# The first attention of a transformer block rebuilt in the form of the second: float32r parts, heads in the two halves of the array, weighted sums between odd and even heads

### What does this kernel compute?

```python
def block(x):                                  # x: 8 x 1024 x 256, float32
    x = x + attn_a(layernorm(x))               # 16 query heads, 4 key/value heads, width 16
    x = x + ffn(layernorm(x))                  # 32 experts, top 1, capacity 320
    x = x + attn_b(layernorm(x))               # 16 heads, width 16, with biases
    x = x + ffn(layernorm(x))
    return x

def attn_a(x):                                 # q, k, v projected, k and v repeated for 4 heads each
    scores = einsum('bhqd,bhkd->bhqk', q / 4, k)
    dist = clip(pos_k - pos_q, -127, 127) + 127
    scores = scores + einsum('bhqd,kqd->bhqk', q / 4, E[dist])
    attn = softmax(scores, axis=-1)
    return einsum('bhqk,bhkd->bhqd', attn, v) @ Wo.T
```

### What does the change do?

The first attention now runs through the same function as the second. Its projection writes two float32r parts where it wrote three bf16 parts. Scores and maxima are taken with 48 (50) rows, even heads in one half of the array and odd heads in the other. The product with E takes two blocks of queries in two matmuls of 254 columns into one bank; one ScalarE copy takes both out, and GpSimd fills the 128 columns behind them. The far maximum of 640 or 768 columns is one VectorE instruction where it was two. Scores, E products and turned maxima share a ring of three banks, with an exponential for each head where it was one for two. The loop is gone. In both attentions the weighted sums of a window (512 columns, four heads) stand between the odd and the even heads' maxima; the second attention had them at the window's end, and the first had two sets of 256 columns. Stores of the results move from ScalarE's queue to SyncE's.

```diff
-        parts = sb("parts", [P, 4, 3, CHUNK], BF16) if A else sb("parts", [P, 4, 2, CHUNK], F32R)
+        parts = sb("parts", [P, 4, 2, CHUNK], F32R)
         full = sb("full", [P, 4, CHUNK])
-        rest = sb("rest", [P, 4, CHUNK]) if A else None
...
-                        nc.scalar.copy(part(m, rows, 0), full[0:rows, m, :]).then_inc(s["q1"], 1)
-                def second_parts(c, half, b):
-                    for m, (prod, rows, scale, col) in enumerate(tensors):
-                        act.wait_ge(s["r1"], M * c + (m + 1))
-                        nc.scalar.copy(part(m, rows, 1), rest[0:rows, m, :]).then_inc(s["q2"], 1)
-                chunks(act, [(1, root), (0, first_parts), (1, copy)] + ([(0, second_parts)] if A else []))
+                        nc.scalar.copy(parts[0:rows, m, 0, :], full[0:rows, m, :]).then_inc(s["q1"], 1)
+                chunks(act, [(1, root), (0, first_parts), (1, copy)])
...
+WIN = KT
+WINDOWS = UNITS * WIN
+K2 = 3 * HD
+K2M = K2 + 2
+NREL2 = NREL - 1
+HEADS = (0, 2, 1, 3)
+LEAD_MAX = 13
+LEAD_REL = 20
+LEAD_TURN = 5
+BANDS = 3
+BIASES = 8
+def windows(stages):
+    for k in range(-3 * WIN - 1, WINDOWS + 2 * WIN):
+        for ahead, every, step in stages:
+            if 0 <= k + ahead < WINDOWS and (k + ahead) % every == 0:
+                step(k + ahead)
+def ring_places(A):
+    found = {}
+    def put(*what):
+        found[what] = len(found)
+    windows(([(LEAD_REL, 1, lambda g: put("r", g))] if A else [])
+            + [(0, 1, lambda g: put("s", g, 0)), (0, 1, lambda g: put("s", g, 1)),
+               (0, 1, lambda g: put("s", g, 2)), (0, 1, lambda g: put("s", g, 3)),
+               (LEAD_TURN, WIN, lambda g: put("t", g // WIN))])
+    return found
...
+        if A:
+            mpart = sb("mpart", [P, 2, HG * 4, 2])
+            rel = sb("rel", [P, NREL2], F32R)
+            relsb = sb("relsb", [P, 4, 2, REL])
+            bias = sb("bias", [P, BIASES, 2, 3 * P])
+            near = sb("near", [P, BANDS, HG, 4, 3 * P])
+            relative_parts(nc, emb, rel, identF)
         pE = psum("pE", [P, 3, HALF])
         pM = psum("pM", [P, 2, 2, HALF])
         pO = psum("pO", [P, HALF])
@@ -991,6 +555,21 @@
...
+                        wait(pe, s["pe_free"], at_ring["s", g, n] - 2)
+                        out = pE[:, at_ring["s", g, n] % 3, :]
+                        keys = ks[row:row + K2M, (u // 2) % 3]
+                        if not A:
+                            nc.tensor.matmul(out, keys[:, h // 2, w * P:(w + 1) * P], qs[row:row + K2M, u % BODY, h // 2, :],
+                                             start=True, stop=True).then_inc(s["pe_full"], 1)
+                            return
+                        left = [b for b in range(4) if 4 * qh + b >= w + 2]
+                        right = [b for b in range(4) if 4 * qh + b <= w - 2]
+                        for v, blocks in ((0, left), (1, right)):
+                            if blocks:
+                                cols = slice(blocks[0] * P, (blocks[-1] + 1) * P)
+                                last = nc.tensor.matmul(out[:, cols], keys[:, v, w * P:(w + 1) * P],
+                                                        qs[row:row + K2M, u % BODY, h // 2, cols], start=True, stop=True)
+                        if len(left) + len(right) == 4:
+                            last.then_inc(s["pe_full"], 1)
+                    return step
+                def near_scores(n):
+                    def step(g):
+                        u, w, (_, _, qh) = place(g)
+                        blocks = [b for b in range(4) if abs(w - 4 * qh - b) <= 1]
+                        if w == 0 and n == 0:
+                            pe.wait_ge(s["band_ready"], 2 * (u + 1))
+                        for b in blocks:
+                            r = w - 4 * qh - b
+                            last = nc.tensor.transpose(pE[:, at_ring["s", g, n] % 3, b * P:(b + 1) * P],
+                                                       near[:, u % BANDS, HEADS[n], b, (r + 1) * P:(r + 2) * P], identF[:, :])
+                        if blocks:
+                            last.then_inc(s["pe_full"], 1)
                     return step
...
+                            wait(pe, s["max_free"], reduced(u, h, qb) - 2)
+                        query = qs[row:row + K2, u % BODY, h // 2, qb * P:(qb + 1) * P]
+                        keys = ks[row:row + K2, (u // 2) % 3]
+                        if not A:
+                            last = nc.tensor.matmul(pM[:, odd, half, :], query, keys[:, h // 2, half * HALF:(half + 1) * HALF],
+                                                    start=True, stop=True)
+                        else:
+                            q = 4 * qh + qb
+                            runs, col = [], 0
+                            for v, first, n in ((0, 0, q - 1), (1, q + 2, KT - q - 2)):
+                                while n > 0:
+                                    m = min(n, 4 - col % 4)
+                                    runs.append((col, v, first, m))
+                                    col, first, n = col + m, first + m, n - m
+                            runs.append((col, 0, q + window(q)[0], len(window(q))))
+                            for c, v, first, m in runs:
+                                if c // 4 == half:
+                                    last = nc.tensor.matmul(pM[:, odd, half, (c % 4) * P:(c % 4 + m) * P], query,
+                                                            keys[:, v, first * P:(first + m) * P], start=True, stop=True)
                         if half == 1:
                             last.then_inc(s["max_full"], 1)
                     return step
+                def relative(g):
+                    u, h, qb = of_relative(g)
+                    row = 64 * (h % 2)
+                    if g % WIN == 0:
+                        pe.wait_ge(s["qs_in"][u % BODY], 96 * (u // BODY + 1))
+                    wait(pe, s["pe_free"], at_ring["r", g] - 2)
+                    for k in range(2):
+                        last = nc.tensor.matmul(pE[:, at_ring["r", g] % 3, k * NREL2:(k + 1) * NREL2],
+                                                qs[row:row + K2, u % BODY, h // 2, (qb + k) * P:(qb + k + 1) * P],
+                                                rel[row:row + K2, :], start=True, stop=True)
+                    last.then_inc(s["pe_full"], 1)
...
-                windows([(0, 1, scores(0)), (LEAD_MAX, 1, maximum(1, 0)), (0, 1, scores(1)), (LEAD_MAX, 1, maximum(1, 1)),
-                         (0, 1, scores(2)), (LEAD_MAX, 1, maximum(0, 0)), (0, 1, scores(3)), (LEAD_MAX, 1, maximum(0, 1)),
-                         (-1, 1, weigh), (WIN - TURN_AT + 1, WIN, turn_max)])
+                windows(([(LEAD_REL, 1, relative)] if A else [])
+                        + [(0, 1, scores(0)), (LEAD_MAX, 1, maximum(1, 0)), (0, 1, scores(1)), (LEAD_MAX, 1, maximum(1, 1))]
+                        + ([(0, 1, near_scores(0)), (0, 1, near_scores(1))] if A else [])
+                        + [(-1, 1, weigh),
+                           (0, 1, scores(2)), (LEAD_MAX, 1, maximum(0, 0)), (0, 1, scores(3)), (LEAD_MAX, 1, maximum(0, 1))]
+                        + ([(0, 1, near_scores(2)), (0, 1, near_scores(3))] if A else [])
+                        + [(LEAD_TURN, WIN, turn_max)])
...
-                        nc.vector.reduce_max(nm[:, u % 2, at:at + 1], pM[:, odd, :, :].rearrange("p a k -> p (a k)"),
-                                             AX.X, negate=True).then_inc(s["max_free"], 1)
+                        h = 2 * (w // 4) + odd
+                        at = h * 4 + qb
+                        flat = pM[:, odd, :, :].rearrange("p a k -> p (a k)")
+                        dve.wait_ge(s["max_full"], reduced(u, h, qb))
+                        if not A:
+                            nc.vector.reduce_max(nm[:, u % 2, at:at + 1], flat, AX.X, negate=True).then_inc(s["max_free"], 1)
+                            continue
+                        blocks = window(4 * qh + qb)
+                        far, lo = (KT - len(blocks)) * P, (blocks[0] + 1) * P
+                        r = relative_of(u, h, qb)
+                        nc.vector.reduce_max(mpart[:, u % 2, at, 0:1], flat[:, 0:far], AX.X)
+                        dve.wait_ge(s["bias_in"][r % BIASES], 16 * (r // BIASES + 1))
+                        nc.vector.tensor_tensor_reduce(out=near[:, u % BANDS, h, qb, lo:lo + len(blocks) * P],
+                                                       in0=flat[:, far:T], in1=bias[:, r % BIASES, qb % 2, lo:lo + len(blocks) * P],
+                                                       scale=1.0, scalar=-3.0e38, op0=ALU.add, op1=ALU.max,
+                                                       accum_out=mpart[:, u % 2, at, 1:2]).then_inc(s["max_free"], 1)
...
+                def tail(g):
+                    pool.wait_ge(s["pe_free"], at_ring["r", g] + 1)
```

(123 more changed lines are left out.)

422 lines of the change are left out of this document (51 added, 371 removed).

### What does the profiler show before the change?

One profiled execution on the slowest core, in us unless ns is written; L12 is line 12 of the kernel. 1 busy time (PEld: TensorE's weight loads), 2 busy tenths in 40 slices (PEclk: granted clock), 3 DMA queues, 4 the chain that ended last, 5 costly groups with the idle time before them and its releaser, 6 DMA issues. The chain is left out here.

```text
span 5539.1 us, 100547 instructions
## 1 busy us (share of the span) xinstructions
PE 4637.8 (84%) x30890; PEld 2387.2 (43%) x30890; DVE 3749.9 (68%) x7712; ACT 2962.4 (53%) x4812; POOL 1305.8 (24%) x1214
## 2 busy tenths in 40 slices
PE   7589888888888888889568967899999999956692
PEld 4334444444444444444455644333333333335461
DVE  5567666666676766666571267899999999858222
ACT  3357666666666666666111112588888888810110
POOL 2223223222223223222260056000000000037204
PEclk8779999999999999999779989799999999977796
DMA  6677666666666666665435557222222222132455
GB/s 178 193 221 206 190 191 200 190 193 193 199 197 198 194 198 200 197 191 155 140 109 165 166 182 254 60 61 57 61 61 55 60 58 62 39 101 79 131 178 158
DMA packets 643109, 819.69 MB, mean 148 GB/s; under 512 B 97592, under 2 KB 558384, under 8 KB 642521
## 3 DMA queue, kind: packets, MB, share of 16 engines
q1 hardware_dynamic: 621528, 770.94, 48.1%
q0 software_dynamic: 12288, 32.80, 1.9%
q10 hardware_dynamic: 8704, 8.93, 0.9%
HBM read 453.72 MB, written 359.40 MB: 147 GB/s over the span
## 5 line engine op out<-in xcount | busy, mean ns | idle before, releaser
L1123 DVE TENSOR_REDUCE Ba_nm<-Ba_pM 128x1 f32<-128x1024 f32 x1024 | 1205.3, 1219 | 138.0 <-PE Ba_pM L1083 138.0
L1144 ACT ACTIVATE Ba_probs<-Ba_pE 128x512 f32<-128x512 f32 x2048 | 1066.3, 604 | 240.7 <-PE Ba_pE L1067 232.8
L823 DVE TENSOR_REDUCE Aa_mpart<-Aa_pM 128x1 f32<-128x512 f32 x1024 | 707.6, 691 | 674.0 <-PE Aa_pM L717 653.7
L897 ACT ACTIVATE Aa_probs<-Aa_pE 128x1024 f32<-128x1024 f32 x1024 | 1048.9, 1024 | 133.3 <-PE Aa_pE L767 71.2
L717 PE MATMUL Aa_pM<-Aa_ks,Aa_qs 96*128 96x128 bf16 (+3 forms) x3456 | 826.8, 307 | 143.9 <-DVE Aa_mpart L823 124.5
L1083 PE MATMUL Ba_pM<-Ba_ks,Ba_qs 48*128 48x512 f32 x2048 | 814.3, 473 | 37.6 <-DMA Ba_ks<-kb_parts 34.2
L1067 PE MATMUL Ba_pE<-Ba_qs,Ba_ks 50*128 50x512 f32 x2048 | 749.7, 446 | 56.7 <-ACT Ba_probs L1144 23.2
L885 ACT COPY Aa_relsb<-Aa_pX 128x382 f32<-128x382 f32 x1024 | 489.4, 478 | 523.0 <-PE Aa_pX L685 505.5
L785 PE MATMUL Aa_pO<-Aa_probs,Aa_vals 128*32 128x256 f32 x8192 | 688.3, 409 | 72.7 <-ACT Aa_osb L903 39.2
L762 PE MATMUL Aa_pE<-Aa_qs,Aa_ks 99*128 99x512 bf16 (+3 forms) x2048 | 655.7, 321 | 37.9 <-issue 37.8
L1067 PEld LDWEIGHTS Ba_pE<-Ba_qs,Ba_ks 50*128 50x128 f32 x2048 | 339.8, 185 | 644.1 <-ACT Ba_probs L1144 557.1
(11 more groups left out here) (252 smaller groups left out, 5003.5 us busy)
## 6 DMA issues: line engine op xcount, KB each, us to landing
Aa_bias<-relative_rows SPq DMA_DIRECT2D x512, 384.0 KB, 4.2
relative_rows<-Aa_relsb SPq DMA_DIRECT2D x512, 382.0 KB, 3.9
Ba_qs<-qb_parts SPq DMA_DIRECT2D x384, 64.0 KB, 2.3
Ba_ks<-kb_parts SPq DMA_DIRECT2D x192, 128.0 KB, 4.4
vb<-Bp_vs SPq DMA_DIRECT2D x64, 256.0 KB, 3.2
qb_parts<-Bp_parts SPq DMA_DIRECT2D x32, 512.0 KB, 4.0
kb_parts<-Bp_parts SPq DMA_DIRECT2D x32, 512.0 KB, 3.5
Ba_vals<-vb SPq DMA_DIRECT2D x32, 512.0 KB, 3.8
```

The lines of the kernel that those rows point to most:

```text
L823: nc.vector.reduce_max(part[:, 0:1], pM[:, 0, :], AX.X).then_inc(s["max_free"], 1)
L897: nc.scalar.activation(probs[:, kk % 4, :, :], pE[:, kk % 2, :, :], ACT.Exp).then_inc(s["probs"], 1)
L1123: nc.vector.reduce_max(nm[:, u % 2, at:at + 1], pM[:, odd, :, :].rearrange("p a k -> p (a k)"), AX.X, negate=True).then_inc(s["max_free"], 1)
L1144: nc.scalar.activation(probs[:, g % 2, HEADS[n], :], pE[:, ring_bank(w, n), :], ACT.Exp).then_inc(s["pe_free"], 1)
```

### How long did it take before?

| | us |
|---|---|
| time before, median of 3 (5544.68 to 5554.27) | 5549.68 |
| profiled execution, its own time | 5540.85 |
| its span | 5539.1 |
| TensorE busy (PE) | 4637.8 (84%) |
| VectorE busy (DVE) | 3749.9 (68%) |
| ScalarE busy (ACT) | 2962.4 (53%) |
| GpSimd busy (POOL) | 1305.8 (24%) |

### What was predicted before the run?

The prediction took TensorE, busy 89%, as the limit of the first attention; 5,550 - 280 (first attention) - 20 (second attention) - 15 (first projection) = 5,235 us, range 5,060 to 5,430.

### Did it help?

The edit cost 0.96% of the run time.

The changed kernel takes 5,601.07 us (median, 5,587.91 to 5,605.85); the kernel before took 5,551.98 us beside it. The ratio is 1.0096, with a 95% interval of 1.0073 to 1.012: slower by 1%. The forecast was 5,235 us, 6% faster.

The account below looks back on a forecast made before the run.

Parts of the forecast that it names:

- The sums between odd and even heads: Second attention: the moved weighted sums would fill some of VectorE's 92 us per 1,000 waiting for scores, saving 20 us.
- 4.05 us a window: First attention: a window (two steps) would take 4.05 us, 0.55 us less, 512 times, about 280 us saved.
- The sum of TensorE's work: First attention, per window: score columns 1.4 to 1.9 us, transposes 1.05, weighted sums 1.07; together 3.5 to 4.0 us.
- the waits for VectorE and ScalarE: First attention: windows without near blocks would wait for these engines, each needing about 3.1 us a window; expected window 4.05 us.
- The rival named in the forecast: First attention: narrow float32r matmuls do not overlap, window 4.87 us, total 5,690 us; slower by over 0.2% had chance 0.09.
- The 215 ns: First attention: the rival's cost for each narrow float32r piece, taken from what a float32 transpose of 128 columns adds.
- the first projection: Projection of the first attention: writing one part fewer would save 15 us.

### Why was the prediction wrong?

**The main cause is where the weighted sums stand.** The changed kernel takes 5,601 us, 1% more than before. With the sums put back at the end of each window and all else of the change kept, it takes 5,133 us, 7.5% less than before. The new position alone turned a gain of about 400 us into a loss of 50. With the sums left in the middle and only ScalarE's copy of the old sums moved three exponentials earlier the kernel takes 5,298 us: 304 of the 468 us go with the wait for that copy and the low clock behind it, the rest with the position and the slack that it loses.

**The sums between odd and even heads were forecast to give the second attention 20 us; they cost it 112.** This step failed in its sign. It read VectorE's wait for scores (92 us per 1,000) as something that a more even spacing of TensorE's work would fill. It did not ask what the moved instructions wait for. At each unit's border they wait for ScalarE to copy the old sums out of the same bank, and that copy stands behind the first exponential of the window: from the window's end it is done, from the middle TensorE idles 1.0 us, 64 times, 64 us. With the copy three exponentials earlier and the sums still in the middle the second attention took 1,412 us instead of 1,474. A third buffer for exponentials and sums taken two windows behind (the copy keeps its place behind the sums) gave 20 us more, and the last 25 us, to the 1,367 with the sums at the end, go with the position itself. Moving the sums in the kernel before, and nothing else, gave the same 1,474 us.

**The first attention was forecast at 4.05 us a window, 280 us less; it took 4.46 (2,282 us over 512), 31 us less.** (The 4.60 us a window that it started from were read in the middle of the stage; over the whole stage they were 4.52, 2,313 us, so 4.05 would have been worth about 240 us.) The sum of TensorE's work was good: with the sums at the end it is busy 3.64 us a window (1,864.91 over 512), inside the forecast 3.5 to 4.0. The window takes 3.75 there, a gain of 393 us, more than forecast: the waits for VectorE and ScalarE that were to bring it to 4.05 are nearly absent (TensorE idles 55 us in the whole stage, against 254 before), and the clock, 0.94 before, is whole. What failed are two steps: the moved sums were given no price in this stage, and the clock was left out. The terms were taken at the clock of the rows they came from, 0.94 and 0.99, and the forecast never asked what the new order would make of it. Nor did it use what the row of the first attention's old sums shows, a wait for the same copy (31 us per 1,000). The changed kernel spends 24% of the stage at 1.2 GHz (granted clock 0.88; before it was 0.94). With the copy earlier the clock was 0.99 and the stage 237 us shorter, though the waits removed are only 58 us (64 times 0.9); by this estimate about 180 us of it go with the clock. The other direction shows that this is cause and not company: with the sums at the end, a copy that stands two exponentials later brings back a 0.9 us wait at each border, takes the clock from 1.00 to 0.90, and costs 220 us. Most of the price thus shows as busy time and not as idle time, and this is why the busy share misleads: TensorE looks busier in this stage after the change (95%) than before it (89%).

**The remaining 118 us of the first attention** (2,038 us with the sums in the middle and full slack, 1,920 at the end) go with the order itself. 97 of them are more busy time of TensorE (1,962 against 1,865 us) at nearly the same clock (0.99 and 1.00). Its instructions are the same and their durations add up to the same (5,631 and 5,625 us), so fewer of them run at the same time; the other 20 us are idle time. ScalarE's waits rise too, from 0.91 to 1.26 us a window. Why the middle position lets fewer run together was not tested.

**The rival named in the forecast did not come about:** narrow float32r matmuls of 128 and 254 columns that would cost 215 ns each and not overlap. By it TensorE would be busy 4.87 us a window; with the sums at the end it is busy 3.64. Matmuls of 128 columns have a mean of 275 ns there beside 465 ns for 512, so the time still goes with the columns. The 215 ns were too high as well: the row of the transposes, 227.9 us for 1,166 of them, gives 195. For the first projection 15 us were forecast; the stretch up to the first exponential was 13 us shorter (334.3 to 321.4), but with the old projection in place it also came out at 322.4, so this term is neither confirmed nor refuted. The range, 5,060 to 5,430 us, would have held the kernel with the sums at the end (5,133) and both middle ones with more slack (5,298 and 5,266); it did not hold this one, since no way to the slow side in it was that of a moved instruction that meets a wait. That two of these fall near 5,235 us is not the forecast coming true: the sums in the middle, which it counted as a gain, cost time in both.

### What carries over to other kernels?

Before moving an instruction within a software pipeline, list each semaphore that it waits for and where the releasing instruction stands in its own engine's order; idle time that the move should fill says nothing about that. A short wait once a unit can cost several times its length if TensorE's clock falls behind it, and it then shows as busy time: read the granted clock of the stretch beside the busy share. When a change of several parts comes out near zero, put the smallest part back first.

### What did the runs show of the hardware?

TensorE's granted clock fell from full to half behind a stretch in which it was busy 2.37 of 3.42 us, with one wait of 0.90 us in it, and stayed at half for 17 us of work with no idle time. With the sums at the window's end and the copy late it stayed there for up to 61 us. Half clock took 24% of the first attention with such waits at the borders, 2% without (0.88 and 0.99). The clock fell behind 24 of the 64 borders, and 19 times in the kernel with the late copy. The second attention had waits of 1.0 us at its borders too, and its clock stayed at 1.00 from 3,600 to 4,900 us, so a wait of this length does not bring the clock down everywhere; what makes the difference between the two stages, and between the borders of the first, is open.

Matmuls that share the array can cover more or less of each other by their order alone: the same instructions of the first attention, 5,625 and 5,631 us in sum, kept TensorE busy for 1,865 us with the weighted sums at the window's end and for 1,962 us with the sums in its middle.

The Trainium skill, "TensorE: Matmul & The Clock Gate", section "A second HAM failure mode: psum-queue depth-cycling", says of one bf16 kernel that short idle times of TensorE between groups of matmuls made its clock go back and forth between its two levels. The traces of the first attention agree (0.88 with the border wait, 1.00 with the sums at the end); those of the second do not show it.
